# From the second batch on, the split parts of q and k pass through a DRAM scratch and are stacked four units at a time; the order of the steps is new

### What is the reference?

```python
xn = layernorm(x)                                   # no scale, no shift
q, k, v = split(xn @ qkv_w + qkv_b, 3)              # qkv_w 512 x 1536, 32 heads of 16
q, k = rope(q), rope(k)                             # halves of 8 within a head
scores = einsum('bqhd,bkhd->bhqk', q, k) / 4 + causal mask
ctx = einsum('bhqk,bkhd->bqhd', softmax(scores), v)
s = ctx @ out_w + out_b
gates = softmax(top-2 of 4 of (xn @ router_w.T))    # 4 experts of rank 16
g = silu(sum_e gates[e] * (xn @ A[e].T) @ B[e].T * 4)
out = x + s * g
```

### What was edited?

1. For the second to the fourth batch (b from 1 to 3), the parts of q (w = 0) and of k (w = 1) are each written to a scratch in DRAM by one DMA (step spill), and a half of the stack, four units, is loaded from it by six DMAs with a semaphore for each half. A half's load waits for both spills of its batch and for the tt steps of all units of the same half of the batch before. The first batch keeps the six DMAs for each unit.
2. For this, the columns of the q and k weights and biases are reordered within each group of eight units on the host (head dimension outside, unit inside), so that the partitions of one unit lie 8 apart in parts. The rope operations get the same reordering in their access patterns.
3. parts is freed for the next batch by the spills and no longer by the stack loads.
4. The rope table and the rows of the bias are loaded from ScalarE's queue instead of SyncE's, v_bias after the last q/k/v weight load; the second rstd of batch 0 waits for the first normalized tile.
5. TURNS is a new order of all steps.

The diff, with the order cut:

```diff
     for kind in ("qkt", "mid"):
         kinds[kind] = [(b, t, w) for b in range(NB) for t in range(2) for w in range(2)]
+    kinds["spill"] = [(b, w) for b in range(1, NB) for w in range(2)]
...
+        spill = [nc.dram_tensor(f"spill{b}", (6, P, 4 * S), BF16, kind="Internal").ap() for b in range(1, NB)]
...
+        half_in, spilled = [sem(f"half_in{g}") for g in range(2)], sem("spilled")
...
-                if i == 1:
-                    sp.wait_ge(bias_split, 1)
-                    sp.wait_ge(bias_zeroed, 1)
-                    for row, part in enumerate((bias_hi, bias_lo)):
-                        sp.dma_start(bias_rows[row:row + 97:32, 0:E].rearrange("c (p j) -> c p j", j=BC).bitcast(F32),
-                                     part).then_inc(bias_rows_in, 16)
+                if i == NWQ - 1:
                     sp.dma_start(v_bias[:, :], bias[0:1, 2 * E:3 * E].broadcast_to([P, E])).then_inc(v_bias_in, 16)
-                    sp.dma_start(rope_t[:, :, :, :], rope.rearrange("(t p) a d -> p t a d", p=P)).then_inc(rope_in, 16)
...
                     _, b, u = step
-                    sp.wait_ge(parts_ready, 4 * (b + 1))
-                    if b:
-
-                        sp.wait_ge(t_full, 3 * (NU * (b - 1) + u + 1))
-                    for slot, (qp, kp) in enumerate(((0, 0), (0, 1), (0, 2), (1, 0), (1, 1), (2, 0))):
-                        sp.dma_start(stack[D * slot:D * (slot + 1), :, 4 * u:4 * u + 4, :],
-                                     parts[D * u:D * (u + 1), qp:4 + kp:3 + kp - qp, :, :]).then_inc(stack_in[u], 16)
+                    pairs = ((0, 0), (0, 1), (0, 2), (1, 0), (1, 1), (2, 0))
+                    if b == 0:
+                        sp.wait_ge(parts_ready, 4)
+                        for slot, (qp, kp) in enumerate(pairs):
+                            sp.dma_start(stack[D * slot:D * (slot + 1), :, 4 * u:4 * u + 4, :],
+                                         parts[u::NU, qp:4 + kp:3 + kp - qp, :, :]).then_inc(stack_in[u], 16)
+                    else:
+
+                        sp.wait_ge(spilled, 32 * b)
+                        sp.wait_ge(t_full, 3 * (NU * (b - 1) + u + 4))
+                        kept = spill[b - 1].rearrange("a (d u) n -> d a (u n)", d=D)
+                        for slot, (qp, kp) in enumerate(pairs):
+                            sp.dma_start(stack[D * slot:D * (slot + 1), :, 4 * u:4 * u + 16, :]
+                                         .rearrange("d a h s -> d a (h s)"),
+                                         kept[:, qp:4 + kp:3 + kp - qp, 4 * S * u:4 * S * (u + 4)]
+                                         ).then_inc(half_in[u // 4], 16)
+                if kind == "spill":
+
+                    _, b, w = step
+                    sp.wait_ge(parts_ready, 4 * b + 3 + w)
+                    sp.dma_start(spill[b - 1].rearrange("a p n -> p a n")[:, 3 * w:3 * w + 3, :],
+                                 parts[:, 3 * w:3 * w + 3, :, :].rearrange("p a g s -> p a (g s)")).then_inc(spilled, 16)
...
+                    if b == 0 and t == 1:
+
+                        pool.wait_ge(xn_ready, 1)
...
             act.dma_start(bias_raw, bias.rearrange("o (p j) -> (o p) j", p=P)).then_inc(bias_in, 16)
+            act.dma_start(rope_t[:, :, :, :], rope.rearrange("(t p) a d -> p t a d", p=P)).then_inc(rope_in, 16)
+            act.wait_ge(bias_split, 1)
+            act.wait_ge(bias_zeroed, 1)
+            for row, part in enumerate((bias_hi, bias_lo)):
+                act.dma_start(bias_rows[row:row + 97:32, 0:E].rearrange("c (p j) -> c p j", j=BC).bitcast(F32),
+                              part).then_inc(bias_rows_in, 16)
...
-                        for u in range(NU):
-                            act.wait_ge(stack_in[u], 96 * b)
+                        for u in range(NU if b == 1 else 0):
+                            act.wait_ge(stack_in[u], 96)
+                        if b > 1:
+                            act.wait_ge(spilled, 32 * (b - 1))
...
-                    q = misc(step)[:, :].rearrange("p (h d) -> p h d", d=D)
-                    dve.tensor_tensor(qk_rot[:, t, w, :].rearrange("p (h d) -> p h d", d=D), q,
-                                      cos_t[:, t:t + 1, :].broadcast_to([P, H, D]), ALU.mult)
+                    cos = cos_t[:, t, :].unsqueeze(1).unsqueeze(3).broadcast_to([P, 4, D, NU])
+                    sin = sin_t[:, t, :].rearrange("p (a d) -> p a d", a=2).unsqueeze(1).unsqueeze(4)
+                    dve.tensor_tensor(qk_rot[:, t, w, :].rearrange("p (g d u) -> p g d u", g=4, u=NU),
+                                      misc(step)[:, :].rearrange("p (g d u) -> p g d u", g=4, u=NU), cos, ALU.mult)
...
-                    pe.wait_ge(stack_in[u], 96 * (b + 1))
+                    pe.wait_ge(half_in[u // 4] if b else stack_in[u], 96 * max(b, 1))
```

More of the change, by code:

```diff
@@ L38 @@
 TURNS = """
[L39 to L73, removed]
+bias ln_stats*2 ln_apply*2 weights xt weights*4 xt proj.0.0.0.012 proj.0.0.1.0 proj.0.0.0.3 proj.0.0.1.123
@@ new lines @@
+weights proj.0.1.0.0123 proj.0.1.1.0123 qkt seed qkt mid*2 qkt*2 proj.0.1.2.0123 mid*2 ln_stats stack.0.0
+ln_stats stack.0.1 proj.0.0.3.0123 proj.0.0.2.0 proj.0.1.3.0123 proj.0.0.2.12 ln_apply*2 experts proj.0.0.2.3
+xt*2 gate_a weights proj.1.0.1.012 row*2 proj.1.1.0.0 stack.0.2 stack.0.3 rmax seed proj.1.1.0.12 rmax
+proj.1.0.1.3 row seed rmax stack.0.4 row proj.1.0.0.01 rmax proj.1.1.0.3 stack.0.5 seed row rmax proj.1.0.0.2
+row rmax msplit weights seed proj.1.0.2.0 stack.0.7 proj.1.0.0.3 proj.1.0.2.123 proj.1.0.3.01 row*2 ln_stats mt
@@ new lines @@
+proj.1.1.1.012 rmax seed row rmax*2 seed row rmax seed row rmax seed ln_apply row rmax msplit tt*2 row*2 rmax
+seed ln_stats proj.1.0.3.23 row rmax*2 ln_apply tt seed mt proj.1.1.2.0 proj.1.1.1.3 tt proj.1.1.2.12 row rmax
+seed tt row rmax seed proj.1.1.2.3 gate_b xt tt proj.1.1.3.01 row rmax msplit tt proj.1.1.3.23 xt qkt*2 pv mid*2
+stack.0.6 row*2 rmax qkt seed qkt proj.2.0.0.01 mid*2 tt*2 rmax seed row rmax proj.2.0.0.23 spill*2 proj.2.1.0.0
+tt*2 row rmax mt ln_stats*2 proj.2.1.0.12 row proj.2.1.0.3 rmax proj.2.0.1.0 seed row proj.2.0.1.1 ov rmax
@@ new lines @@
+msplit tt*2 qkt proj.2.0.1.2 tt seed tt proj.2.0.1.3 ln_apply mt pv ov gmt tt*2 otok.0.0.0 otok.0.0.1 tt*2
+stack.1.0 row rmax row seed tt rmax seed proj.2.1.1.01 row rmax tt*2 row rmax seed row rmax seed pv ov gate_a
+row tt*2 row rmax*2 proj.2.1.1.2 msplit mid row rmax seed*2 proj.2.1.1.3 row rmax qkt proj.2.0.2.012 stack.1.4
+mt row rmax row seed pv row rmax*2 msplit seed proj.2.0.3.0 proj.2.0.2.3 row ov row rmax*2 mid proj.2.0.3.1
+seed*2 proj.2.0.3.23 qkt*2 row rmax tt*2 proj.2.1.2.0123 mid spill mid mt row rmax row rmax delta*2 proj.2.1.3.0
@@ new lines @@
+seed*2 proj.2.1.3.12 ln_apply proj.2.1.3.3 tt*2 row rmax msplit xt*2 row rmax tt*2 seed row proj.3.0.0.01 rmax
+seed gate_b proj.3.0.0.23 row tt*2 row rmax*2 mt pv tt*2 seed ctxt.0.0.0 proj.3.1.1.0 gate_a proj.3.1.1.12 tt*2
+row rmax seed row rmax msplit ov proj.3.0.1.0 proj.3.1.1.3 proj.3.0.1.123 mt tt*2 pv spill stack.2.0 row tt ov
+rmax seed row rmax otok.0.1.0 seed proj.3.1.0.01 tt*2 row rmax proj.3.1.0.2 row tt row rmax seed rmax seed
+proj.3.1.0.3 tt row rmax tt msplit qkt*2 tt*2 row rmax ctxt.0.0.1 row rmax pv otok.1.0.0 mid*2 seed*2 tt*2 gmt
@@ new lines @@
+otok.0.1.1 row*2 mt stack.2.4 wo.0.0.0 ov rmax*2 qkt*2 seed mid row wo.0.0.12 spill rmax tt*2 seed row rmax
+msplit wo.0.0.3 mid tt*2 row rmax row rmax seed*2 pv mt row tt*2 proj.3.0.3.01 row rmax row rmax*2 ctxt.0.1.0
+seed proj.3.0.3.2 seed otok.1.0.1 tt*2 row rmax msplit ov proj.3.0.3.3 row rmax tt*2 row seed spill pv rmax seed
+tt ov tt otok.1.1.0 mt row*2 rmax proj.3.1.2.0 rmax proj.3.1.2.1 proj.3.1.3.0 seed gate_b proj.3.1.3.1
+proj.3.1.2.23 proj.3.1.3.23 row rmax row rmax ctxt.0.1.1 seed tt*2 wo.0.1.01 stack.3.0 row rmax seed row rmax
@@ new lines @@
+seed msplit wo.0.1.23 tt ctxt.1.0.1 tt ctxt.1.0.0 row rmax mt pv tt*2 row rmax row rmax delta wo.1.0.01 seed*2
+tt*2 row ov rmax msplit row rmax wo.1.0.23 ctxt.1.1.0 seed tt*2 row rmax seed mt pv tt*2 row rmax otok.1.1.1
+delta wo.1.1.0 row*2 rmax*2 ov ctxt.1.1.1 seed*2 tt*2 stack.3.4 pv ov row rmax msplit wo.1.1.12 tt*2 row rmax
+row rmax seed*2 wo.1.1.3 mt tt row rmax tt row rmax seed otok.2.1.0 row rmax otok.2.1.1 proj.3.0.2.012 row rmax
+msplit seed ctxt.2.0.1 tt proj.3.0.2.3 tt row tt row pv rmax seed rmax seed mt row rmax tt row rmax seed
@@ L74 @@
+otok.2.0.0 tt row gmt otok.2.0.1 tt rmax row rmax msplit ctxt.2.0.0 tt ov delta*2 tt*2 pv ov tt mt wo.2.0.01
+tt*2 wo.2.0.23 ctxt.2.1.0 tt*2 otok.3.0.0 otok.3.0.1 ctxt.2.1.1 tt*2 pv ov tt*2 wo.2.1.0 gate_a gate_b
+wo.2.1.123 pv ov gmt ctxt.3.1.0 otok.3.1.0 ctxt.3.0.0 otok.3.1.1 ctxt.3.0.1 delta*2 wo.3.0.012 ctxt.3.1.1
+wo.3.0.3 wo.3.1.0123
 """
@@ L624, in _ @@
                         dve.wait_ge(rope_done, r - 1)
-                    q = misc(step)[:, :].rearrange("p (h d) -> p h d", d=D)
```

(15 more changed lines are left out.)

### What did one profiled run look like?

The page is one execution under the profiler, slowest core; times in us unless marked ns, Lnnn a source line. Parts: engine busy times, 40 slices in busy tenths (PEclk is TensorE's granted clock), DMA queues, the critical chain, the costliest instruction groups (busy, mean ns, idle before and its releaser), DMA issues.

```text
span 229.0 us, 5609 instructions
## 1 busy us (share of the span) xinstructions
PE 206.6 (90%) x1920; PEld 164.4 (72%) x1920; DVE 162.1 (71%) x364; ACT 140.9 (61%) x278; POOL 125.3 (55%) x237
## 2 busy tenths in 40 slices
PE   7879789989779999999899999789989889899993
PEld 7647687867667677669697878478877667677672
DVE  6665577998956698787748788667768669962552
ACT  2461532545768866676965785658777787867520
POOL 7219971567738674754655563719743645556401
PEclk9999999999999999999999999999999999999999
DMA  6999015545520455554035546420454555301102
GB/s 212 283 406 318 18 21 104 106 86 102 107 38 4 89 99 93 102 94 88 3 54 92 103 84 136 92 53 0 86 131 85 106 123 98 86 3 48 50 0 92
DMA packets 15817, 22.30 MB, mean 97 GB/s; under 512 B 5166, under 2 KB 5422, under 8 KB 15790
## 3 DMA queue, kind: packets, MB, share of 16 engines
q1 hardware_dynamic: 14686, 21.62, 41.9%
q10 hardware_dynamic: 1104, 0.34, 0.6%
HBM read 7.00 MB, written 2.10 MB: 40 GB/s over the span
## 4 chain that ended last, share of the span: by engine, by line
SPq 54%; PE 12%; POOL 10%; DMA 10%; ACT 6%; issue 5%; DVE 2%; DVEq 0%; ACTq 0%
SPq L345 51%; POOL parts L419 5%; DMA stack<-parts 5%; DMA stack<-in_w_all 3%; PE o_bank L885 3%; POOL w_lo L405 2%; POOL qk_rot L410 2%; ACT parts L478 2%; ACT parts L486 2%; PE misc_bank L761 2%; PE misc_bank L763 2%; PE misc_bank L762 2%; PE t_bank L861 2%; DMA o_t<-in_bias 1%; ACT row_bank L515 1%
## 5 line engine op out<-in xcount | busy, mean ns | idle before, releaser
L671 DVE TENSOR_REDUCE mx<-row_bank 128x4 f32<-128x512 f32 x96 | 63.8, 686 | 15.7 <-PE row_bank L834 15.3
L439 POOL TENSOR_SCALAR_AFFINE_SELECT probs<-probs 128x256 f32<-128x256 f32 (+1 forms) x96 | 45.4, 484 | 41.3 <-ACT probs L526 39.4
L526 ACT ACTIVATE probs<-t_bank 128x512 f32<-128x512 f32 x96 | 52.9, 596 | 13.7 <-PE t_bank L861 13.4
L515 ACT ACTIVATE row_bank<-row_seed 128x512 f32<-128x512 bf16 x64 | 38.0, 602 | 20.8 <-DVE mx L671 20.5
L804 PE MATMUL misc_bank<-w_lo,x_hi 128*128 128x512 f32 (+2 forms) x128 | 44.0, 355 | 0.0
L805 PE MATMUL misc_bank<-w_hi,x_lo 128*128 128x512 f32 (+2 forms) x128 | 42.6, 344 | 0.0
L834 PE MATMUL row_bank<-stack 96*128 96x128 bf16 x384 | 33.8, 220 | 7.5 <-DMA stack<-parts 5.5
L834 PEld LDWEIGHTS row_bank<-stack 96*128 96x128 bf16 x384 | 24.1, 97 | 15.7 <-DMA stack<-parts 9.0
L802 PE MATMUL misc_bank<-w_hi,x_hi 128*128 128x512 f32 (+2 forms) x128 | 31.3, 362 | 3.3 <-ACT w_hi L462 1.7
L861 PE MATMUL t_bank<-stack 99*128 99x256 bf16 (+1 forms) x256 | 31.5, 247 | 0.7 <-ACT probs L526 0.6
L410 POOL TENSOR_TENSOR qk_rot<-qk_rot,rope_sin_part 128x512 f32<-128x512 f32 x16 | 20.4, 1282 | 12.3 <-DVE rope_sin_part L628 12.2
(11 more groups left out here) (109 smaller groups left out, 326.3 us busy)
## 6 DMA issues: line engine op xcount, KB each, us to landing
stack<-parts SPq DMA_DIRECT2D x192, 64.0 KB, 2.4
stack<-in_w_all SPq DMA_DIRECT2D x4, 512.0 KB, 5.9
out<-fin SPq DMA_DIRECT2D x7, 256.0 KB, 2.4
xs<-in_x SPq DMA_DIRECT2D x3, 512.0 KB, 10.4
stack<-in_w_all SPq DMA_DIRECT2D x2, 580.0 KB, 8.4
probs<-in_w_out SPq DMA_DIRECT2D x2, 512.0 KB, 10.9
xs<-in_x SPq DMA_DIRECT2D x2, 256.0 KB, 2.7
v_bias<-in_bias SPq DMA_DIRECT2D x1, 256.0 KB, 4.0
```

Of the source, the lines that this page charges most:

```text
L439: pool.affine_select(out=own, in_=own, compare_op=ALU.is_ge, fill=0.0, base=0, pattern=[[0, heads], [1, P]], channel_multiplier=-1).then_i ...
L515: nc.scalar.activation(row_bank[n % 2][:, :], row_seed[:, :], ACT.Copy).then_inc(row_seeded, 1)
L526: nc.scalar.activation(probs[:, n % NPR, :], t_bank[n % 2][:, :], ACT.Exp, scale=SCALE).then_inc(exp_done, 1)
L671: dve.tensor_reduce(m[:, o:o + 4, (2, 0, 1)[i]], row_bank[n_ % 2][:, :].rearrange("p (h n) -> p h n", h=4), AX.X, ALU.max).then_inc(row_ma ...
```

### How long did it take before?

| what | value |
|---|---|
| median of 3 runs | 232.28 us (231.72 to 232.81) |
| the profiled execution's own time | 230.82 us |
| its span in the profile | 229.0 us |
| granted TensorE clock, mean | 0.998 |
| TensorE busy | 206.6 us, 90% |
| VectorE busy | 162.1 us, 71% |
| ScalarE busy | 140.9 us, 61% |
| GpSimd busy | 125.3 us, 55% |
| first and last row matmul start | 38.0 us, 202.1 us |

### Did it help?

New time over old: 1.249, so slower.

| | before | after |
|---|---|---|
| median | 232.0 us (230.6 to 232.8, 4 runs) | 288.98 us (288.4 to 289.4, 4 runs) |
| span of the profiled execution | 229.0 us | 287.7 us |
| granted TensorE clock, mean | 0.998 | 0.893 |
| TensorE busy | 206.6 us | 224.4 us |
| TensorE without work (span less busy) | 22.4 us | 63.3 us |

The ratio is 1.249 (95% interval 1.242 to 1.256): the change costs 57 us. The predicted time was 228.8 us.

What follows compares the result with a forecast made beforehand. TensorE was taken as the bound, busy 206.6 of 229.0 us. Stack waits (-4.5), weight-load side (-1), start's bias wait (-0.5) and batch starts with coarser freeing (+2.5) gave 232.3 - 3.5, or 228.8 us, between 224.5 and 234.

Steps and rivals of the forecast that it cites:

- about 4 us for 1.5 MB: Stack loads from scratch: a half's 1.5 MB would take about 4 us at 379 GB/s, the busiest stretch's rate.
- the way to the other side: Half loads from DRAM: half rate, some 3 us wait in each of three batches, about 236 us; slower overall, chance 0.21.
- the way from the last part through the scratch to the first row step: Start of a batch: spill, half load, two landings and issues would take about 11 to 13 us, where it was 6.
- the 9 to 12 row steps: Work the new order leaves in batches 2 and 3: 15 to 20 us, covering the longer way nearly everywhere.
- exposed batch starts and coarser freeing: Cost at batch starts and in releasing the stack: +2.5 us.
- A term of the start: Kernel start: the bias wait leaving SyncE's queue would save 0.5 us.
- TensorE's 5.5 us of waits on the stack: Idle matmul time before the row matmuls: mostly gone, -4.5 us.
- The forecast of 1.5% less: Whole kernel: 228.8 us, from 232.3; chance 0.65 for faster by over 0.5%.

### Why was the prediction wrong?

**The main cause.** The row steps of a unit wait on one semaphore for a whole half of the stack, 1.5 MB, although they read a quarter of it. A half's loads can start only when the tt steps of the half's last unit in the batch before are done; from the first issue the order has 6 to 8 us of other work on TensorE (for the first half from 82.4 us to 88.5 us, where TensorE runs out), and the half takes 13 to 14 us to land (82.3 to 95.7 us with small loads). That leaves some 7 to 9 us without work for each of the six half loads. Shown by one difference: with the half cut into 24 small loads behind one semaphore the kernel took 278.8 us and TensorE waited 41.3 us in six waits on the stack; with the same 24 loads, sent at the same time, and a semaphore for each unit it took 225.9 us and waited once, for 0.5 us. The prediction had both sides of this wrong, how long a half takes and how much work covers it; the next two points take them in turn.

**The speed of a half load was mis-sized.** The prediction took about 4 us for 1.5 MB, from the 379 GB/s of the weight loads, which go to 128 partitions. The six loads of a half go to 16 adjacent partitions each, and moved 115 to 124 GB/s with the DMA engines shown busy all the time. By themselves, in a program without any computation, they took 15.7 us, and 9.6 us to 16 partitions 6 apart, with nothing else changed. That one change in the kernel brought 289.0 down to 246.8 us. The two causes share the same holes, so what each is worth can't be added up: faster loads behind one semaphore take away 42 us, and where each unit has its own semaphore, the 13 us that a half of small loads takes cost 0.5 us of waiting at most. The profile before could not tell this rate: between 80 and 97 us its loads of 64 KB to 16 partitions moved 98 GB/s at 0.53 of the DMA engines' time, but with 0.594 us for an issue no more than 110 GB/s was possible, whatever the partitions. The prediction did name slow loads to 16 partitions as the way to the other side, but at half of 379 GB/s, where it was a third, and with 3 us at three places, where it was 7 to 9 us at six.

The Trainium skill ("SBUF — State Buffer", Door 1: The DMA port swizzle) says that a transfer's bandwidth depends on how many of 16 ports its partitions reach. By its table 16 adjacent partitions from 0 on reach 4, and 16 partitions 6 apart from 0 on reach 13. The direction agrees with the trace. The size does not: the measured factor is 1.6 by themselves and 1.9 in the kernel (217 against 115 GB/s), far from 13 to 4.

**The cover was counted from the wrong point.** The prediction compared the way from the last part through the scratch to the first row step, 11 to 13 us, with the 9 to 12 row steps that the order puts between them, and asked this once for each batch. The spills were indeed no obstacle: beyond its other waits SyncE waited for them 0.7 us in all, before the first half load. But before the other five half loads SyncE's wait for the tt steps ended last; over all six it waited 68.5 us for them. The room that counts is the one from there to the half's first row step, and it exists twice for each batch. The prediction gave all of it 2.5 us, as "exposed batch starts and coarser freeing"; it was 50.1 us of TensorE's waits. That the freeing is coarser is harmless in itself, 225.9 against 224.1 us; the coarser arrival is not.

**A small load on another queue was not thought of.** The maxima's rows, 12 KB for each pair of units, go to the same stack on ScalarE's queue. Beside 256 KB loads they took up to 11.9 us and account for 29.7 of the 50.1 us. This is a second face of the same holes and not their sum: with 64 KB loads behind the same one semaphore it shrinks to 0.2 us and the kernel still takes 278.8 us. It is worth the 10 us between 289.0 and 278.8 at most.

The Trainium skill ("DMA: Bandwidth & Descriptors", Back-pressure in remote DMA) says of transfers between cores that stalled writes stall the source engine's other queues too. No run here shows whether that is what holds the small load, which stays within one core.

**The clock was taken as fixed.** Of the 58.7 us by which the span grew, 40.9 are idle time and 17.8 more busy time for the same 1920 matmuls. In the window from 90 to 95 us, inside the first hole and without a matmul, the granted clock fell to 0.61 and was 0.50 (1.2 of 2.4 GHz) in the next 2 us, so the work behind a hole begins at half speed. Where the holes are gone (225.9 us) the busy time is 209.4 us and the mean clock 0.984.

**A term of the start had the wrong sign.** The prediction took 0.5 us off for the bias rows' loads leaving SyncE's queue. Before, TensorE did not wait for them; now they land only at 15.5 us and TensorE waits 1.9 us (up to 2.6 us in the other runs). It is small beside the rest.

**What was right.** The prediction said that the change would take away TensorE's 5.5 us of waits on the stack. Where the half arrives unit by unit, 0 to 0.5 us of them are left, and the kernel is 2.2 to 2.6% faster than before (224.1 beside 230.1 us, 225.9 beside 231.9 us). The forecast of 1.5% less is near that, for a kernel with finer loads and semaphores than the one that was built. Reordered columns, rope patterns and the start, without scratch and new order, measured 1.0045 (0.9993 to 1.0097) of before, and TensorE's waits on the stack were still 5.4 us.

**Open.** How much of those 2.2 to 2.6% is due to the new order and how much to the shorter queue was not separated, as the new order needs the scratch: it places the next batch's splits ahead of the stack loads that would have to read the parts first. Nor was the kernel run with large or spread loads and finer semaphores, so that what the slow rate costs is known only behind one semaphore for a half.

### What carries over to other kernels?

Merging loads saves issue time but joins what waits for them. Before merging, find for every merged load the wait that releases it and the first reader, and compare the room between the two with the time of the whole load. Take that time from a row with the same destination partitions, in which the DMA engines are busy and not the issuing queue. Merging the loads and keeping a semaphore for each piece that is read by itself are separate choices. Look also for small loads on other queues that would run behind the large ones.

### What did the runs show of the hardware that was not expected?

- Six loads of 256 KB, each to 16 adjacent partitions, ran at 100 GB/s by themselves (1.57 MB in 15.7 us) at a DMA share of 0.82; 16 partitions 6 apart gave 164 GB/s, two loads over 96 partitions 179 GB/s. Loads of 64 KB to the same 16 partitions moved 121 GB/s at a share of 0.41. A full "DMA" slice does not mean much is moved.
- A 12 KB load on the other hardware queue landed in 2.3 to 2.7 us beside 64 KB loads and in 7 to 10 us beside 256 KB loads to adjacent partitions.
- Issuing a 64 KB load to the stack took SyncE 0.59 us from the parts, and 0.42 us (median) from DRAM with rows joined on both sides. From DRAM to partitions 6 apart it took 0.59 us again.
- The two 8 KB loads of the bias rows, issued on ScalarE's queue from 5.1 us on, while the weights were streaming, landed 9.3 us after the second issue and made TensorE wait 1.9 us at the start.
